# Token probability, mean and deviation through a gathered table in DRAM, in a feed-forward, attention, feed-forward kernel

**Profile.** The page is one execution under the profiler, slowest core; times in us unless marked ns, Lnnn a source line. Parts: engine busy times, 40 slices in busy tenths (PEclk is TensorE's granted clock), DMA queues, the critical chain, the costliest instruction groups (busy, mean ns, idle before and its releaser), DMA issues.

```text
span 446.5 us, 8158 instructions
## 1 busy us (share of the span) xinstructions
PE 381.3 (85%) x3011; PEld 291.2 (65%) x3011; DVE 244.5 (55%) x724; ACT 146.8 (33%) x304; POOL 177.8 (40%) x310
## 2 busy tenths in 40 slices
PE   8766989999996368888999999997889689999970
PEld 4346879999964155354565665554479679999650
DVE  5756572222221443969879788789545784222210
ACT  3421101111120034366757667565433111111110
POOL 1251001745211043538676674565660017452110
PEclk9989699999998588999999999997889999999995
DMA  8937463329700626404064242300130002188000
GB/s 272 377 87 291 153 219 139 96 83 322 280 22 21 198 47 116 91 15 87 17 102 81 35 114 57 60 26 26 47 95 14 12 25 83 59 321 315 22 24 10
DMA packets 27026, 49.78 MB, mean 111 GB/s; under 512 B 4444, under 2 KB 20576, under 8 KB 25954
## 3 DMA queue, kind: packets, MB, share of 16 engines
q1 hardware_dynamic: 19730, 25.15, 20.7%
q0 software_dynamic: 4512, 21.50, 14.1%
q10 hardware_dynamic: 2736, 2.50, 1.9%
HBM read 34.92 MB, written 6.55 MB: 93 GB/s over the span
## 4 chain that ended last, share of the span: by engine, by line
PE 63%; DVE 19%; issue 5%; SPq 4%; DMA 4%; ACT 2%; POOL 1%; POOLq 0%; DVEq 0%
PE bank L978 23%; PE bank L999 12%; PE bank L1186 3%; PE bank L1384 3%; SPq L1293 2%; PE bank L1325 2%; DVE area L771 2%; PE bank L940 2%; PE bank L1412 2%; PE bank L1433 2%; PE bank L525 2%; SPq L1288 2%; PE bank L968 2%; PE bank L794 1%; DVE mxa L1343 1%
## 5 line engine op out<-in xcount | busy, mean ns | idle before, releaser
L978 PEld LDWEIGHTS bank<-area,W 128*128 128x128 f32 x1024 | 122.2, 196 | 2.6 <-ACT area L1065 1.1
L978 PE MATMUL bank<-area,W 128*128 128x128 f32 x1024 | 122.6, 279 | 0.2 <-ACT area L1065 0.2
L1139 DVE TENSOR_TENSOR area<-area,bank 128x512 f32<-128x512 f32 x34 | 23.4, 687 | 90.8 <-issue 59.7
L999 PE MATMUL bank<-W,area 128*128 128x256 f32 x256 | 65.1, 400 | 4.8 <-issue 4.8
L1391 ACT ACTIVATE area<-bank 128x512 f32<-128x512 f32 x96 | 54.2, 597 | 28.9 <-PE bank L1384 27.7
L1400 POOL TENSOR_SCALAR_AFFINE_SELECT area<-area 128x512 f32<-128x512 f32 x64 | 42.8, 685 | 44.3 <-ACT area L1391 43.8
L999 PEld LDWEIGHTS bank<-W,area 128*128 128x128 f32 x256 | 48.6, 200 | 11.5 <-issue 5.7
L1076 ACT ACTIVATE area<-bank 128x512 f32<-128x512 f32 x34 | 20.3, 597 | 107.1 <-PE bank L978 100.6
L870 POOL DMA_INDIRECT x2d<-area,sidx x17 | 17.0, 1001 | 75.7 <-DVE area L1124 75.4
L1343 DVE TENSOR_REDUCE mxa<-bank 128x2 f32<-128x512 f32 x64 | 43.7, 683 | 4.9 <-PE bank L1327 4.9
L870 POOL DMA_INDIRECT out<-area,sidx x17 | 17.0, 1003 | 69.8 <-DVE area L1124 69.5
(11 more groups left out here) (201 smaller groups left out, 580.9 us busy)
## 6 DMA issues: line engine op xcount, KB each, us to landing
W<-wall SPq DMA_DIRECT2D x24, 512.0 KB, 6.1
area<-area SPq DMA_DIRECT2D x48, 128.0 KB, 3.7
area<-x SPq DMA_DIRECT2D x8, 256.0 KB, 5.8
area<-x2d SPq DMA_DIRECT2D x8, 256.0 KB, 4.8
rows<-area ACTq DMA_DIRECT2D x8, 256.0 KB, 2.7
area<-JV SPq DMA_DIRECT2D x48, 32.0 KB, 3.5
area<-x,gidx POOLq DMA_INDIRECT x18, 3.1
area<-rows,gidx POOLq DMA_INDIRECT x18, 2.9
```

Source lines behind the costliest of these rows:

```text
L978: last = pe.matmul(ps[:, i * P:(i + 1) * P], W[:, w:w + P], xT[:, j % 2, c, :], start=(c == 0), stop=(c == C - 1))
L999: last = pe.matmul(bank[6][:, 0:H], hT[:, n % 2, i, :], W[:, bass.ds(off + at, H)] if mixed(n) else W[:, off + at:off + at + H], start=(i ...
L1139: v.tensor_tensor(out, sil[:, n % 2, :], bank[2 + n % 2][:], ALU.mult).then_inc(f_h[l], 1)
```

**Starting point.**

- median of three runs: 447.91 us (445.94 to 449.92)
- the profiled execution: time, span: 448.19 us, 446.5 us
- TensorE matmuls busy: 381.3 us, 85% of the span
- VectorE, ScalarE, GpSimd busy: 244.5, 146.8, 177.8 us
- mean granted TensorE clock: 0.932 of full speed
- chain of waits, TensorE and VectorE: 63% and 19% of the span
- of it, the products of one-hots and values (line 771, VectorE): 2% of the span
- row gathers, 18 for each feed-forward: median 3.1 and 2.9 us from issue to landing

**Reference program.**

```python
def ffn(hidden, router_w, gate_w, up_w, down_w):   # 2048 tokens x 256, 8 experts, inner size 512
    route = sigmoid(x @ router_w)
    max_ind = argmax(route, axis=1)
    max_prob = take_along_axis(route, max_ind[:, None], axis=1)
    for e in range(8):
        h = silu(x @ gate_w[e]) * (x @ up_w[e])
        out = out + where(max_ind == e, h @ down_w[e], 0.0)
    return out * max_prob

x = L0_attn_x                                      # (8, 256, 256) float32
x = x + 0.5 * ffn(layernorm(x), ...)
x = x + attention(layernorm(x), ...)               # causal, 16 query heads, 4 key heads of 16
x = x + 0.5 * ffn(layernorm(x), ...)
```

**Modification.** The one-hot matmuls carry two values for each token instead of eleven, the two parts of its number, summed in PSUM. Probability, mean and deviation are written by the sync queue into a table in DRAM with four numbers for each token, once for each phase, and GpSimd gathers 128 rows of that table beside the 128 rows of each tile, two transfers on one semaphore. Placement is cut into two functions that run in two successive tiles, and the one-hots, the products, the slots and the choice of experts move to other tiles. In the last attention groups the transposed heads alternate between two PSUM banks, the normalisation statistics of the last two batches are computed together behind the attention, and the steps of routing are issued in other places. The diff, cut to its core:

```diff
 EARLY = 3
 WARM = 10
 PHASE_TILES = ((0, TA), (TA, NT))
-NV = 11
+NV = 2
 XG, OB, QB, VB = NE, 4, 3, 4
 FIRST_B = 5
 STAGE = 8
-SIDE = (0, 3)
+SIDE = (0, 2)
+FINAL = B - 1
+LATE = NH // 4 * B - 7
 
 
...
@@ -136,6 +138,7 @@
 
         rows = dram("rows", (T, H))
         x2d = dram("x2d", (T, H))
+        stats = [dram(f"stats{l}", (T, 4)) for l in range(2)]
         ffn_out = [x2d, out]
...
@@ -632,34 +644,36 @@
             v = nc.vector
             t0, t1 = PHASE_TILES[phase]
             n = t1 - t0
-            sgt, eqt, pmt, payt, prt, valst = (a[:, t0:t1] for a in (sg, eq, pm, pay, pr, vals))
-            mxt = payt[:, :, 0]
+            sgt, eqt, pmt, payt, mxt = (a[:, t0:t1] for a in (sg, eq, pm, pay, mx))
+            desc = cst("desc").unsqueeze(1).to_broadcast([P, n, NE])
             mark(v.tensor_copy(payt[:, :, 1], mv[:, t0:t1, 0]), seen)
             mark(v.tensor_copy(payt[:, :, 2], rsf[:, t0:t1]), seen)
             v.wait_ge(s_ex[l], phase + 1)
             link(v.tensor_scalar(sgt, sgt, 1.0, None, ALU.add), seen)
             link(v.reciprocal(sgt, sgt), seen)
             link(v.tensor_reduce(mxt, sgt, AX.X, ALU.max), seen)
+            v.tensor_scalar(payt[:, :, 0], mxt, 0.5, None, ALU.mult).then_inc(s_py, 1)
             link(v.tensor_tensor(eqt, sgt, mxt.unsqueeze(2).to_broadcast([P, n, NE]), ALU.is_equal), seen)
-            desc = cst("desc").unsqueeze(1).to_broadcast([P, n, NE])
             link(v.tensor_tensor(eqt, eqt, desc, ALU.mult), seen)
             link(v.tensor_reduce(pmt, eqt, AX.X, ALU.max), seen)
             v.tensor_tensor(oh[:, t0:t1], desc, pmt.unsqueeze(2).to_broadcast([P, n, NE]),
                             ALU.is_equal).then_inc(s_oh[l], 1)
 
-            mark(v.tensor_copy(valst[:, :, 0:2], cstb("toks").rearrange("p (t k) -> p t k", k=2)[:, t0:t1]), seen)
-            link(v.tensor_copy(valst[:, :, 2:5], payt), seen)
-            link(v.tensor_tensor(prt, payt, valst[:, :, 2:5], ALU.subtract), seen)
-            link(v.tensor_copy(valst[:, :, 5:8], prt), seen)
-            mark(v.tensor_tensor(valst[:, :, 8:11], prt, valst[:, :, 5:8], ALU.subtract), seen)
+        def write_stats(eng, l, phase):
+
+            t0, t1 = PHASE_TILES[phase]
+            eng.wait_ge(s_py, 2 * l + phase + 1)
+            eng.dma_start(stats[l][P * t0:P * t1, :].rearrange("(t p) k -> p t k", p=P),
+                          pay[:, t0:t1, :]).then_inc(s_pt[phase], 16)
+
+        toks = cstb("toks").rearrange("p (t k) -> p t k", k=NV)
 
         def first_values(l, seen):
 
             v = nc.vector
-            v.wait_ge(dve, seen[0])
             v.wait_ge(s_oh[l], 1)
             v.tensor_tensor(V1, oh[:, 0:TA].unsqueeze(2).to_broadcast([P, TA, NV, NE]),
-                            vals[:, 0:TA].unsqueeze(3).to_broadcast([P, TA, NV, NE]), ALU.mult).then_inc(s_ja[l], 1)
+                            toks[:, 0:TA].unsqueeze(3).to_broadcast([P, TA, NV, NE]), ALU.mult).then_inc(s_ja[l], 1)
 
         def first_ranks(l, seen, ranks):
...
@@ -668,12 +682,12 @@
             link(v.tensor_tensor(rg[:, 0:TA], ranks[:, 0:TA * NE].rearrange("p (t e) -> p t e", e=NE),
                                  oh[:, 0:TA], ALU.mult), seen)
             link(v.tensor_reduce(pa[:], rg[:, 0:TA], AX.X, ALU.max), seen)
+            mark(v.tensor_copy(rk[:, 0:TA], ranks[:, 0:TA * NE].rearrange("p (t e) -> p t e", e=NE)), seen)
             h = TA // 2
             for t in (0, h):
                 v.tensor_tensor(R1[:, t:t + h, :], cstb("iota").unsqueeze(1).to_broadcast([P, h, P]),
                                 pa[:, t:t + h].unsqueeze(2).to_broadcast([P, h, P]),
                                 ALU.is_equal).then_inc(s_ja[l], 1)
-            mark(v.tensor_copy(rk[:, 0:TA], ranks[:, 0:TA * NE].rearrange("p (t e) -> p t e", e=NE)), seen)
 
         def slots(l, phase, seen, ps):
...
@@ -681,18 +695,11 @@
             j0, n = ((0, NE), (NE, NSB))[phase]
             done = (s_ia, s_ib)[phase][l]
             v.wait_ge((s_sa, s_sb)[phase][l], 1)
-            link(v.tensor_copy(sl[:, :, 0:n], ps[:, 0:NV * n].rearrange("p (k j) -> p k j", k=NV)), seen)
-            link(v.scalar_tensor_tensor(out=tf[:, 0:n], in0=sl[:, 0, 0:n], scalar=float(PAD), in1=sl[:, 1, 0:n],
-                                        op0=ALU.add, op1=ALU.add), seen)
-            v.tensor_scalar(gidx[:, j0:j0 + n], tf[:, 0:n], float((TA * P, T)[phase] - 1), None,
-                            ALU.min).then_inc(done, 1)
-            v.tensor_copy(sidx[:, j0:j0 + n], tf[:, 0:n]).then_inc(done, 1)
-            msj = ms[:, :, j0:j0 + n]
-            link(v.tensor_tensor(msj, sl[:, 2:5, 0:n], sl[:, 5:8, 0:n], ALU.add), seen)
-            link(v.tensor_tensor(msj, msj, sl[:, 8:11, 0:n], ALU.add), seen)
+            v.tensor_scalar(gidx[:, j0:j0 + n], ps[:, 0:n], float(PAD), float((TA * P, T)[phase] - 1),
+                            ALU.add, ALU.min).then_inc(done, 1)
+            v.tensor_scalar(sidx[:, j0:j0 + n], ps[:, 0:n], float(PAD), None, ALU.add).then_inc(done, 1)
             if phase == 0:
                 mark(v.tensor_copy(na[:, 0, :], ps[:, NV * NE:NV * NE + NE]), seen)
-            link(v.tensor_scalar(msj[:, 0], msj[:, 0], 0.5, None, ALU.mult), seen)
 
         def rest_places(l, seen, ranks):
...
@@ -766,11 +777,8 @@
 
             v = nc.vector
             v.wait_ge(s_jj[l], 1)
-            h = NT // 2
-            for t in (0, h):
-                v.tensor_tensor(J1[:, t:t + h], J[:, t:t + h].unsqueeze(2).to_broadcast([P, h, NV, NSB]),
-                                vals[:, t:t + h].unsqueeze(3).to_broadcast([P, h, NV, NSB]),
-                                ALU.mult).then_inc(s_jb[l], 1)
+            v.tensor_tensor(J1, J[:].unsqueeze(2).to_broadcast([P, NT, NV, NSB]),
+                            toks.unsqueeze(3).to_broadcast([P, NT, NV, NSB]), ALU.mult).then_inc(s_jb[l], 1)
 
...
@@ -863,7 +873,9 @@
             table = (x, rows)[l]
             if l == 1 and j < NE:
                 table = rows[0:TA * P]
-            gather_from(table, xg[:, j % XG, :], tile_of(j), f_g[l][j % XG])
+            t = tile_of(j)
+            gather_from(table, xg[:, j % XG, :], t, f_g[l][j % XG])
+            gather_from(stats[l][0:TA * P] if j < NE else stats[l], ms[:, t, :], t, f_g[l][j % XG])
 
         def scatter(l, j):
...
@@ -903,10 +915,9 @@
             p.wait_ge(s_ia[l], 2)
             if l == 1:
                 rows_written(p, 0)
+            p.wait_ge(s_pt[0], 16 * (l + 1))
             for j in range(XG):
                 gather(l, j)
-            if l == 1:
-                round_newton(B - 1, seen)
             for j in range(1, NP):
                 p.wait_ge(f_o[l], j)
...
@@ -1041,14 +1056,12 @@
                 if j + 1 < NP:
                     ffn_transpose(l, j + 1)
                 if l == 1 and j == 0:
-                    ln_transpose(2, B - 1, bank[4])
-                if l == 1 and j == 1:
                     logits(B - 1, bank[7])
                 if j == SIDE[l]:
                     rest_ranks_pe(l, bank[7])
                 if j >= 1:
                     ffn_down(l, j - 1, offs[j - 1])
-                if j == SIDE[l] + 2:
+                if j == SIDE[l] + 3:
                     rest_slots_pe(l, bank[4])
                 if j == MIX - 2:
...
@@ -1155,25 +1169,26 @@
                     normalise(0)
                 if j + 1 < NP:
                     normalise(j + 1)
-                hidden(j)
                 if l == 1 and j == 0:
                     round_last(seen)
                 if l == 1 and j == 1:
                     route_scale(1, 1)
-                if l == 1 and j == 2:
+                hidden(j)
+                if l == 1 and j == 1:
                     route_choice(1, 1, seen)
                 if j == SIDE[l]:
                     rest_places(l, seen, bank[7])
                 if j == SIDE[l] + 1:
+                    rest_positions(l, seen)
+                if j == SIDE[l] + 2:
                     rest_onehots(l)
-                if j == SIDE[l] + 2:
                     rest_values(l)
-                if j == SIDE[l] + 3:
-                    rest_experts(l, seen)
                 if j >= 1:
                     finish(j - 1)
-                if j == SIDE[l] + 2:
+                if j == SIDE[l] + 3:
                     slots(l, 1, seen, bank[4])
+                if j == SIDE[l] + 4:
+                    rest_experts(l, seen)
             further(NP, tiles_over(v, l))
 
 
...
@@ -1424,25 +1439,34 @@
                 a.wait_ge(a_ot, n - 1)
             a.copy(OT[:, n % 2, :], bank[5][:, (n % 2) * S:(n % 2) * S + S]).then_inc(a_os, 1)
 
+        def heads_bank(n):
+
+            return bank[3] if n >= LATE and n % 2 else bank[7]
+
         def a_heads_pe(n):
             pe = nc.tensor
             pe.wait_ge(a_os, n + 1)
-            if n >= 1:
+            if n > LATE:
+                pe.wait_ge(a_x3, n - 1)
+            elif n == LATE:
+                pe.wait_ge(a_am, 3 * NG * B)
```

(138 more changed lines are left out.)

2 lines of the change are left out of this document (1 added, 1 removed).

**Estimate beforehand.** TensorE was taken as the limit, waiting on VectorE's program order in three stretches. Gains of 8, 0, 4 and 4 us gave 447.9 - 16 = 432, with new waits 433 us; 8 in 10 between 427 and 441.

**Outcome.** The kernel now needs 4.2% less time.

| | before | after |
|---|---|---|
| median of ten runs | 447.88 us | 429.27 us |
| ratio, 95% interval | | 0.9584 (0.9542 to 0.9626) |
| the profiled execution: time, span | 448.19, 446.5 us | 425.98, 424.2 us |
| TensorE matmuls, VectorE, GpSimd busy | 381.3, 244.5, 177.8 us | 370.8, 229.3, 207.9 us |
| mean granted TensorE clock | 0.932 | 0.954 |

The kernel became 18.6 us shorter.

What follows compares the result with a forecast made beforehand.

Steps and rivals of the forecast that it cites:

- new waits: Whole kernel: some of the summed gain would be lost to new waits, so 433 us instead of 432.
- Its yardstick, a whole tile: First feed-forward: placement becomes two pieces of about 4 us, each nearly fitting under one tile's matmuls (5.52 us).
- The first feed-forward: First to fourth gate: 12.0 us lost to placement, products and slot matmuls; 4 left after the change, gain 8.
- Its start: First feed-forward's start: slot chain about 1.5 us shorter, one more gather issue of about 1.2 behind table write; sum 0.
- The late attention: Late attention: two banks, less routing work and no normalisation round in the last groups gain 4 us.
- The second feed-forward: First to seventh gate: 8.8 us lost; the same cut leaves about 5, gain 4.
- The other side of the forecast: Both layers: late gathers and GpSimd's doubled issues make tiles to the twelfth wait about 2 us; near 480 us; slower 0.05.

**Why the prediction was right.**

The forecast was 433 us, from a sum of 16 us with one taken off for new waits; measured were 429.3, inside the range of 427 to 441.

**The main cause** is that no piece of VectorE's side work in the first feed-forward tiles is longer than a tile's matmuls (5.5 us) any more: the placement chain held VectorE for 8 us in one tile, now for 4.2 and 4.0 us in two. With the two halves put back into one tile, and all else as changed, the kernel took 441.2 us beside 446.0 for the kernel before; by the ratios 13.3 of the 18.6 us were gone (with about 3 of uncertainty), and TensorE idled 4.54 and 3.50 us at the same two places as in the kernel before (4.51 and 3.51). The forecast had this step: VectorE runs its list in order, the next tile's normalisation stands behind the chain, and TensorE waits at that tile's transposes. Its yardstick, a whole tile, was a little wide: with 8.0 us in one piece TensorE idled 4.54 us and not the 2.5 by which 8.0 exceeds 5.5, since it had only 4.0 us of work left ahead of those transposes when the piece began.

**The slow clock behind an idle time** belongs to the price. In the joined kernel (both halves of the chain in one tile) the down projections behind the two idle times took 3.34 and 3.62 us, near twice the 1.89 of an undisturbed one. The granted clock was 0.56 and 0.50 there (44.4 to 48.3 and 342.8 to 347.0 us), at or near the lower of the two levels of 1.2 and 2.4 GHz; in the changed kernel it was 1.00 from 36.0 to 43.4 us, over the same tiles. It isn't certain in each execution: in the kernel before, the down projection behind the idle time of 4.51 us took 3.62 us, but the one behind the 3.51 took 1.89, with a granted clock of 1.00 from 357 to 360 us. The Trainium skill, "TensorE: Matmul & The Clock Gate", Part 1, says that a gate sets this clock by how busy the engine has been of late; three of these four idle times agree.

**The first feed-forward**, forecast at 8 us, gained 8.7 in the traces from its first transposes to the gate of the mixed tile, the one whose weights GpSimd gathers (96.06 to 87.36 us). The forecast left 4 of the 12 us that were lost by the fourth gate. Counted to the fifth, behind the slot matmuls in both kernels, the stretch fell from 34.1 to 24.2 us, 2.1 above four undisturbed tiles; a new wait of 0.9 at the mixed tile took part of that back. So the term came out right by two misses that nearly cancel. **Its start**, forecast at nothing, gained 0.6. That is no more than this start varies: in the three traces of kernels with the table the first transposes begin between 28.79 and 29.72 us, at 30.33 in the kernel before. The forecast that the shorter slot chain and the wait for the table nearly cancel fits this.

**The late attention**, forecast at 4 us, gained 3.6 (24.76 to 21.17 us). TensorE's idle time of 3.00 us behind routing became 1.25. With one bank for the late heads 0.9 of the 3.6 was lost again in the trace (in the time 1.6, with 2.8 of uncertainty). The rest is left for the smaller and the moved work, with VectorE busy for 15.2 us of this stretch in place of 19.0; that part was not tried alone, so this is argued and not shown.

**The second feed-forward** is the term that was mis-sized: forecast at 4 us, measured 8.1 (107.75 to 99.69). The forecast left 5 of the 8.8 us that were lost up to the seventh gate; 1.4 were left (34.5 us against 33.1). It judged the stretch as a whole and did not look at what was lost in it: the idle time of 3.51 us behind the placement chain, two of about 1 us for the products, and the slot matmuls of 2.0 us. The two kinds of idle time are gone there and the slot matmuls take 1.0, just as in the first feed-forward.

**The table** was not what the gain hung on. With eleven values and no table, but placement still in two tiles and the products in a tile of their own, the kernel took 431.2 us, 3.6 us behind the changed one with 3.2 of uncertainty. The products still took 4.25 us there, but lay beside a tile's matmuls, and TensorE waited for VectorE 1.00 us at most in those tiles. The small net gain is a larger one with a price: the changed kernel with constants in place of probability, mean and deviation, and no writes or gathers of the table, took 422.4 us, 6.2 less than the changed one by the ratios (with 3.5 of uncertainty) and 9.9 less than the one with eleven values (with 3.9). The traces locate 3.1 of the 6.2; the rest is open. The groups of the profile after show why a table of 16 bytes a row is no cheap transfer for GpSimd:

```profile
L868 POOL DMA_INDIRECT ms<-stats,gidx x36 | 34.3, 953 | 11.0 <-issue 10.7
...
L868 POOL DMA_INDIRECT area<-x,gidx x18 | 17.5, 970 | 9.8 <-issue 5.2
```

A gather of 128 rows of 16 bytes holds GpSimd for 953 ns, one of 128 rows of 1,024 bytes for 970. From issue to landing the medians are 2.5 and 3.9 us. The Trainium skill, "DMA: Bandwidth & Descriptors", section "Anatomy of one DMA — SWDGE (gpsimd) path", gives a transfer that GpSimd issues a fixed cost of about 2.0 us and then its bytes at 436 GB/s; by that a 2 KB gather takes an estimated 2.0 us. This trace's 2.5 agree in kind and are half a microsecond longer.

**The other side of the forecast**, tiles held up one after the other by GpSimd's doubled issues, did not come, though GpSimd issues without a break from 67.8 to 108.4 us in the first feed-forward. The gathers run seven tiles ahead of their use, and TensorE's only idle time behind them in that stretch is 0.87 us at the mixed tile, whose gathered weights are issued behind them. Only at the second tile is there something of it: VectorE waits 5.17 us for its table gather. In the changed kernel the first tile's gate matmuls ran slowly (4.94 us), so TensorE did not notice; with the chain joined they took 3.82 us, and TensorE idled 1.33.

The sum came out 2.6 us short of the measured gain (16 against 18.6). By the traces the second feed-forward gave 4.1 more than forecast, the other touched stretches came within 0.7 of their terms, and the end of the kernel lost 0.6. With 1.9 us in the stretch that the change hardly touches, which count as luck, that makes 22.3 us and not 18.6, since the profiled execution of the changed kernel lies 3.3 below its median. The one us taken off for new waits was too little: the table's transfers alone cost 6.2 us by the time, 3.1 of it seen.

Undone one at a time, the cut of the chain, the table with its two values, and the second bank were worth 13.3, 3.6 and 1.6 us, together 18.5 of the 18.6. With about 3 us of uncertainty on each, this does not rule out that the other moves count too.

**What to carry to other kernels.**

Compare each piece of side work on an in-order engine with the work that the bound engine still has ahead of the step that waits for the piece, not with its time for a whole tile (4.0 and 5.2 us of the 5.5 here, in the two layers of the joined kernel). A piece that fits is nearly free. One that doesn't costs the excess, and it may cost a slow clock behind it as well: 8.0 us against 4.0 left 4.54 us idle here, 4.2 against 3.8 left 0.88, each with the normalisation of the next tile behind the piece. Cutting the piece in two can be worth more than making its arithmetic cheaper (here 13.3 against 3.6 us net of the transfers that took its place), so try the cut first. Price an added gather by its issue on the queue's engine and by what stands behind it in that queue, not by its bytes.

**What the runs showed of the hardware that was not expected.**

The table's write at the start, 1,280 pieces of 16 bytes, took 5.64 us from its issue to its landing, as long as the whole slot chain from there to the indices (5.56), and set the first gather's start. In the joined kernel's trace it landed in time: the first gather was issued at 24.85, 0.30 us behind the indices. On the chain of waits of after:

```profile
18.76 5.64 DMA stats<-pay
24.44 0.91 issue
25.35 1.16 POOL area L868
```

The end of the kernel also got longer. The last scatter is issued 1.55 us after VectorE's last result, with 0.81 in the kernel before, and the span ends 7.5 us after the start of GpSimd's last instruction, with 6.8 before. In the three traces of kernels with the table's transfers the time from the end of the last matmuls to the end of the span is 12.3 to 12.5 us; in the two without them and in the kernel before it is 10.9 to 11.0. What takes these 1.4 us was not tried; GpSimd's longer program is a guess. Timeline, after and then before:

```profile
411.88 0.48 DVE L1138 SCALAR_TENSOR_TENSOR area<-bank,ms,area 128x256 f32<-128x256 f32 x1 [3.84 <-PE bank L1011]
413.91 0.99 POOL L882 DMA_INDIRECT out<-area,sidx  x1 [4.08 <-issue]
416.70 0.09 POOL L939 MEMSET fin<- 1x2 f32 x1 [1.80 <-DMA out<-area,sidx]
```

```profile
435.59 0.48 DVE L1124 SCALAR_TENSOR_TENSOR area<-bank,ms,area 128x256 f32<-128x256 f32 x1 [4.92 <-PE bank L999]
436.88 0.98 POOL L870 DMA_INDIRECT out<-area,sidx  x1 [4.43 <-DVE area L1124]
439.66 0.09 POOL L927 MEMSET fin<- 1x2 f32 x1 [1.80 <-DMA out<-area,sidx]
```
